# Whole 128x1024 softmax tiles and ternary weights on ScalarE in an attention and feed-forward kernel

## The chip, the cores and the metric

The kernel runs on one core of one Trainium2 chip. The metric is the device time of one launch in microseconds (us). Three runs of the kernel before gave 955.62, 957.46 and 958.99 us.

## The reference

The input x is 128 sequences of 32 tokens of width 512, so 4096 rows. Cut to what matters:

```python
# weights of the first projection: 512x512, ternary-like codebook with 128 entries, plus a LoRA product
wg = (weight + lora_delta).reshape(O, I // 128, 128); normalized = wg / exp(scale_log)
w_eff = (cb[searchsorted(thresholds, normalized)] - normalized + normalized) * exp(scale_log) + lora_delta
y = x @ w_eff.T
# attention: layer norm, 8-bit activations, ternary weights (scale = mean |w|), RoPE, 32 heads, 8 KV heads
w_t = clip(round(w / mean|w|), -1, 1) * mean|w|
q, k, v = bitlinear(norm, Wq), bitlinear(norm, Wk), bitlinear(norm, Wv)
attn = softmax(q k / sqrt(16)); x = x + bitlinear(attn @ v, Wo)
# second part: base projection plus 8 gated LoRA experts, RMS norm, 8-bit gated FFN of width 1376
Wgq, Wuq, Wdq = clip(round(W / (max_row|W| / 127)), -127, 127)
x = x + quant(silu(gate) * up) @ Wdq.T
```

## The kernel before, in words

**Two parts.** A front part prepares the weights once. The main part then works on 32 tiles of 128 rows. Four slots hold four tiles at a time, so there are 8 rounds of four tiles. Each engine (TensorE, VectorE, ScalarE, GpSimd, and SyncE, which issues the transfers) runs its own program, and semaphores join them. In the trace they are called PE (PEld for its weight loads), DVE, ACT, POOL and SP.

**The order of the main part** is written out by hand: the string `TURNS` names the slot whose next stage comes next, and all five engines walk through the same list (`rounds`). Inside one engine nothing overtakes: an instruction that waits holds everything behind it.

**The softmax of a tile.** The stage `scores` makes the 128x1024 scores in two PSUM banks and VectorE takes the maximum of every group of 32 (L730). The stage `softmax` subtracts the maxima (L726, two instructions of 128x512), and ScalarE takes the exponential of each half as soon as that half is there (L509). The stage `prob_T` transposes blocks of 32x32 on VectorE (L738, again by halves); then TensorE multiplies with V (L949, stages `pv0` and `pv1`), and VectorE sums the rows (L741).

**The front, by engine.**

- TensorE makes the LoRA product (L832), spreads the reciprocal group scales over the partitions (L836, from the diagonal that VectorE builds at L586), then the scales themselves (L841, from GpSimd's diagonal L353). Later it transposes the rounded rows of the feed-forward weights (L858 for gate and up, L878 for down), and spreads their scales (L869).
- VectorE builds the diagonal (L586), normalises the codebook (L589 to L592), adds the LoRA product to the weights (L599), normalises them (L603), finds the codebook value (L606 to L610), turns the sums of absolute values into the reciprocals of the ternary scales (L615, L617; semaphore `w_stats`), and finishes `w_eff` (L655 to L662; `w_eff_mid`). Then it takes the maximum, scale and reciprocal of every row chunk (L669, L671, L673; `f_scale`), eleven chunks of gate and up rows and four of down rows.
- ScalarE sums absolute values (L432 to L439), scales the ternary weights (L444), scales the cos and sin tables (L446, L447), takes the column means of `w_eff` (L451), and moves each transposed chunk out of PSUM (L457, `f_ev`; L471 and L473 for down).
- GpSimd rounds and clips the ternary weights (L359, then L362, four instructions each; `cast_ready` after the last), and only after that rounds the row chunks (L368, `f_round`) and the down chunks (L372).
- SyncE loads gate and up chunks into four buffers: chunk c may be loaded once chunk c-4 has been transposed (`f_T`). The loads of the four down chunks (L311) stand behind those of row chunks 7, 8, 9 and 10.

The row loop is therefore a ring: SP issues a chunk's loads (L294), VectorE takes its scales, GpSimd rounds it, TensorE transposes it, and SP may issue the next load into the same buffer.

```python
            for j, (src, _) in enumerate(ternary):
                pool.wait_ge(tern_scale, j + 1)
                nc.gpsimd.tensor_scalar(src, src, 1.0, MAGIC, ALU.min, ALU.add).then_inc(tern_round, 1)
```

The main part begins with TensorE's L904 (y = x w_eff), followed by ScalarE's L484 (its sum of squares), GpSimd's L382 and L384 (the reciprocal root), VectorE's L703 and so on.

Of the kernel before, what the change touches and what calls it, by code (L numbers as in the profile page):

```python
# [5 lines left out]
def adaln_attn_ffn_kernel(nc, d):  # L6
# [10 lines left out]
    NT, P, D = d["x_tok"].shape  # L17
    KC = D // P
# [27 lines left out]
    with ctx:  # L46
        def sb(name, shape, dt=f32):
            return ctx.enter_context(nc.sbuf_tensor(name, shape, dt))
# [20 lines left out]
        ident_bf = sb("ident_bf", [P, P], bf16)  # L69
        neg_half = sb("neg_half", [P, 1])  # L70
        eps = sb("eps", [P, 2])
        mask_h = sb("mask_h", [P, HALF])
# [101 lines left out]
        def phase(name, *ns):  # L174
            group, out, before = sems(name), [], 0
            for n in ns:
                out.append(Step(group, before, n, sum(ns)))
                before += n
            return out if len(out) > 1 else out[0]
# [10 lines left out]
        y_sq, yq, yqT, v_ev = phase("cond_act", 1, 1, 1, 1)  # L190
        k_ev, qT, s_exp, attT = phase("att_act", 1, 1, 2, 1)
        aq, aqT, o_ev, x1T_ok = phase("oproj_act", 1, 1, 1, 1)
# [4 lines left out]
        rope_step = phase("rope_step", 2)  # L197
        s_step, s_sum = phase("softmax_dve", 5, 2)
        a_step = phase("a_step", 5)
# [35 lines left out]
        def cols(ap, n):  # L235

            return ap.unsqueeze(2).to_broadcast([ap.shape[0], ap.shape[1], n])

        def rows(ap, n):

            return ap.unsqueeze(1).to_broadcast([ap.shape[0], n, ap.shape[1]])
# [38 lines left out]
        def _(sp):  # L280
# [21 lines left out]
            sp.dma_start(b_c2[:, :], d["c2_b"]).then_inc(ld["c2"], 16)  # L302
            for c in range(BUFS, FC):
                load_rows(c)
                q = c - (FC - KC)
                if q >= 0:
                    if q < 2:
                        sp.wait_ge(w_eff_mid, 1)
                    else:
                        sp.wait_ge(cast_ready, 4)  # L310
                    sp.dma_start(d_f[q], d["ffn_wd"][q]).then_inc(ld_d[q], 16)  # L311

# [20 lines left out]
        def _(pool):  # L333
            pool.dma_start(sl[:, 0:KC * KC], d["scale_log"]).then_inc(ld["sl"], 16)
            pool.dma_start(cbk[:, :], d["codebook"].to_broadcast([P, NCB])).then_inc(ld["cb"], 16)
            for v, n in ((ln_g, "ln_g"), (ln_b, "ln_b"), (rms_g, "rms_g")):
                pool.dma_start(v[:, :], d[n].to_broadcast([P, D])).then_inc(ld["vec"], 16)
            pool.dma_start(ids[:, :], d["ids"]).then_inc(ld["vec"], 16)
            nc.gpsimd.memset(v_m[:, :, :, :], 0.0).then_inc(v_zero, 1)
            nc.gpsimd.memset(neg_half[:, :], -0.5)  # L340
            nc.gpsimd.memset(eps[:, 0:1], 1e-5)
            nc.gpsimd.memset(eps[:, 1:2], 127.0 * 127.0 * 1e-6)
# [8 lines left out]
            pool.wait_ge(ld["consts"], 32)  # L351
            pool.wait_ge(prep, 2)
            nc.gpsimd.tensor_tensor(diag2.rearrange("p (j n) -> p j n", n=P), rows(ident, KC * KC),  # L353
                                    cols(sl[:, 0:KC * KC], P), ALU.mult).then_inc(diag2_ok, 1)

            pool.wait_ge(ste_ok, 1)
            for j, (src, _) in enumerate(ternary):
                pool.wait_ge(tern_scale, j + 1)
                nc.gpsimd.tensor_scalar(src, src, 1.0, MAGIC, ALU.min, ALU.add).then_inc(tern_round, 1)  # L359
            for j, (src, dst) in enumerate(ternary):  # L360
                pool.wait_ge(tern_round, j + 1)
                nc.gpsimd.tensor_scalar(dst, src, MAGIC - 1.0, -MAGIC, ALU.max, ALU.add).then_inc(cast_ready, 1)  # L362

# [58 lines left out]
        def _(act):  # L422
# [18 lines left out]

            act.wait_ge(w_stats, 1)
            for j, (src, _) in enumerate(ternary):
                A(src, src, ACT.Copy, scale=wrecip[:, j:j + 1]).then_inc(tern_scale, 1)  # L444
            for tab in (cos_t, sin_t):
                A(tab[:, 0:D], tab[:, 0:D], ACT.Copy, scale=wmean[:, 0:1])  # L446
                last = A(tab[:, D:QK], tab[:, D:QK], ACT.Copy, scale=wmean[:, 1:2])  # L447
            last.then_inc(tabs_ok, 1)
            act.wait_ge(w_eff_mid, 1)
            for c in range(KC):  # L450
                A(norm[:, c * D:(c + 1) * D], w_eff[:, c, :], ACT.Copy, scale=-1.0 / D, accum_out=w_mean[:, c:c + 1]).then_inc(w_mean_ok, 1)  # L451

            for c, n in enumerate(gu_rows):
                act.wait_ge(f_T, c + 1)
                for j, w in enumerate((w_gate, w_up)):
                    src = psum[2 * (c % BUFS) + j][:, 0:256].bitcast(i16).rearrange("p (k n) -> p k n", k=KC)[:, :, 0:n]
                    last = A(w[:, :, c * P:c * P + n], src, ACT.Copy, bias=-OFF)  # L457
                last.then_inc(f_ev, 1)

            def out_rows(r):  # L460
# [18 lines left out]
            def stage(s, k, it):  # L479
# [25 lines left out]
                if k == "softmax":  # L505
                    for j in range(2):
                        act.wait_ge(s_step.sem[s], s_step.done(it, j + 2))
                        p = prob[s][:, 512 * j:512 * (j + 1)]
                        A(p, p, ACT.Exp, scale=HD ** -0.5).then_inc(s_exp.sem[s], 1)  # L509
                if k == "pv1":  # L510
# [55 lines left out]
        def _(dve):  # L566
# [3 lines left out]
            def step(ins):  # L570

                n_prep[0] += 1
                ins.then_inc(prep, 1)
                dve.wait_ge(prep, n_prep[0])
# [12 lines left out]

            dve.wait_ge(ld["cb"], 16)
            step(V.tensor_reduce(cbx[:, 0:1], cbk[:, :], AX.X, ALU.max, apply_absolute_value=True))  # L589
            step(V.tensor_scalar(cbx[:, 1:2], cbx[:, 0:1], 1e-8, None, ALU.max))  # L590
            step(V.reciprocal(cbx[:, 2:3], cbx[:, 1:2]))
            step(V.tensor_scalar(cbk[:, :], cbk[:, :], cbx[:, 2:3], None, ALU.mult))  # L592

            dve.wait_ge(delta_mm, 1)
            dve.wait_ge(ld["w"], 16)
            for c in range(KC):
                dve.wait_ge(delta_ok, c + 1)
                part = wg[:, c * D:(c + 1) * D]
                last = V.scalar_tensor_tensor(part, psum[c][:, :], 0.5, part, ALU.mult, ALU.add)  # L599
            step(last)  # L600
            dve.wait_ge(bc_mm, 1)
            for c in range(KC):
# [95 lines left out]
            def stage(s, k, it):  # L698
# [12 lines left out]
                if k == "qkv":  # L711
# [10 lines left out]
                                           ALU.mult).then_inc(rope_step.sem[s], 1)  # L722
                def less_max(j):
                    sc = B[j].rearrange("p (h q) -> p h q", q=SEQ)
                    p = prob[s][:, 512 * j:512 * (j + 1)].rearrange("p (h q) -> p h q", q=SEQ)
                    V.tensor_tensor(p, sc, cols(smax[s][:, 16 * j:16 * (j + 1)], SEQ), ALU.subtract).then_inc(s_step.sem[s], 1)  # L726

                if k == "scores":
                    dve.wait_ge(s_mm.sem[s], s_mm.done(it))
                    V.tensor_reduce(smax[s], pair[s].rearrange("p (h q) -> p h q", q=SEQ), AX.X, ALU.max).then_inc(s_step.sem[s], 1)  # L730
                if k == "softmax":
                    dve.wait_ge(s_step.sem[s], s_step.done(it, 1))
                    less_max(0)
                    less_max(1)
                if k == "prob_T":
                    for j in range(2):
                        dve.wait_ge(s_exp.sem[s], s_exp.done(it, j + 1))
                        V.transpose(prob_T[s][:, 512 * j:512 * (j + 1)], prob[s][:, 512 * j:512 * (j + 1)]).then_inc(s_step.sem[s], 1)  # L738
                if k == "softmax_sum":
# [347 lines left out]
```

## Time and profile before

| | |
|---|---|
| median of 3 runs | 957.46 us (955.62 to 958.99) |
| the profiled execution | 957.01 us |
| its span in the trace | 955.2 us |
| TensorE busy | 813.2 us, 85% |
| VectorE busy | 725.5 us, 76% |
| ScalarE busy | 502.5 us, 53% |
| GpSimd busy | 541.6 us, 57% |
| first matmul of the main part (L904) | 116.58 us after the start |

The profiled execution took 1.8 us more than its span, and 0.45 us less than the median. All times of instructions are in us from the start of the span. A share of busy time is a mean over the front and the main part, which have different limits, so each is read from its own rows.

### The profile page before, as it was taken

To read this page: it belongs to the slowest core of one execution; us is meant where nothing else is said; L and a number is where in the kernel's file an instruction comes from. 1 tells how busy PE (TensorE), PEld (TensorE's weight loads), DVE (VectorE), ACT (ScalarE), POOL (GpSimd) and SP (SyncE) were. 2 spreads that over 40 slices of the span, in tenths; PEclk is the share of its full clock that TensorE was granted. 3 is DMA by queue.
4 is the path that set the end of the run, shared out by engine and by line. 5 is a ranking of instruction groups with operands and counts; after the bars stand their busy time and mean duration, and the time that the engine had idled before them with its cause. 6 is when DMAs were issued, how large, how long until landed. Compare 5 with 4: busy or idle time off the path is not lost.

```text
span 955.2 us, 19508 instructions
## 1 busy us (share of the span) xinstructions
PE 813.2 (85%) x7717; PEld 442.4 (46%) x7789; DVE 725.5 (76%) x1657; ACT 502.5 (53%) x1001; POOL 541.6 (57%) x535
## 2 busy tenths in 40 slices
PE   5203678999899989999899989998999999998995
PEld 2102335554455445544555455544554455445552
DVE  4963649876888678877887698868877788779774
ACT  3304435565456555654656555655555555555563
POOL 4396534477436753676437744575367535764375
PEclk9655779999999999999999999999999999999999
DMA  8206300002100220012001200012002200120001
GB/s 322 67 0 243 113 1 2 1 1 99 35 2 1 68 68 1 2 58 76 2 2 34 80 23 1 1 67 68 2 1 68 68 1 2 34 100 2 1 7 39
DMA packets 20539, 42.07 MB, mean 44 GB/s; under 512 B 2736, under 2 KB 3408, under 8 KB 20064
## 3 DMA queue, kind: packets, MB, share of 16 engines
q1 hardware_dynamic: 20112, 39.94, 12.1%
q8 instruction: 62, 1.02, 0.5%
q0 software_dynamic: 336, 0.88, 0.4%
q14 instruction: 29, 0.24, 0.1%
HBM read 32.42 MB, written 8.39 MB: 43 GB/s over the span
## 4 chain that ended last, share of the span: by engine, by line
PE 57%; DVE 17%; ACT 9%; POOL 9%; DMA 4%; issue 3%; SPq 0%; POOLq 0%; DVEq 0%
PE bank L972 10%; PE bank L904 10%; PE bank L989 9%; PE bank L892 5%; PE bank L949 4%; PE bank L1005 4%; PE bank L978 3%; PE bank L969 3%; PE bank L961 2%; ACT area L548 2%; PE bank L930 2%; DMA xT<-in_x_T 2%; POOL area L359 2%; DVE area L803 2%; DVE area L799 1%
## 5 line engine op out<-in xcount | busy, mean ns | idle before, releaser
L409 POOL TENSOR_TENSOR area<-area,up_s 128x512 f32<-128x512 f32 (+1 forms) x96 | 111.6, 1167 | 118.1 <-DVE area L799 117.8
L413 POOL TENSOR_TENSOR area<-area 128x512 f32<-128x512 f32 (+1 forms) x96 | 111.3, 1163 | 21.0 <-DVE area L803 17.5
L904 PE MATMUL bank<-w_eff,xT 128*128 128x512 f32 x256 | 115.8, 598 | 2.6 <-DMA xT<-in_x_T 1.4
L972 PE MATMUL bank<-w_c,area 128*128 128x512 f32 x256 | 115.1, 592 | 0.0
L548 ACT ACTIVATE area<-area,small 128x512 f32<-128x512 f32 (+1 forms) x96 | 65.1, 678 | 73.7 <-DVE area L799 73.7
L989 PE MATMUL bank<-w_up,work_bf 128*128 128x512 bf16 (+1 forms) x376 | 89.8, 357 | 4.3 <-DVE area L803 3.5
L989 PE MATMUL bank<-w_gate,work_bf 128*128 128x512 bf16 (+1 forms) x360 | 85.0, 356 | 6.4 <-ACT work_bf L544 5.5
L803 DVE SCALAR_TENSOR_TENSOR area<-area,bank 128x512 f32<-128x512 f32 (+1 forms) x96 | 60.5, 630 | 32.9 <-ACT area L548 32.9
L1005 PE MATMUL bank<-w_down,area 128*128 128x512 bf16 (+1 forms) x344 | 80.8, 383 | 5.2 <-ACT area L557 4.7
L799 DVE TENSOR_TENSOR area<-bank,gate_s 128x512 f32<-128x512 f32 (+1 forms) x96 | 60.2, 628 | 31.3 <-PE bank L989 31.2
L390 POOL TENSOR_TENSOR area<-area 128x640 f32<-128x640 f32 x32 | 49.3, 1542 | 54.6 <-DVE area L721 54.6
L904 PEld LDWEIGHTS bank<-w_eff,xT 128*128 128x128 f32 x256 | 47.1, 190 | 58.6 <-issue 48.9
L551 ACT ACTIVATE area<-area,small 128x1376 f32<-128x1376 f32 x32 | 46.2, 1443 | 45.8 <-DVE small L819 45.8
L393 POOL TENSOR_TENSOR area<-area,mask_h 128x512 f32<-128x512 f32 x32 | 33.3, 1041 | 61.3 <-ACT area L502 61.3
L972 PEld LDWEIGHTS bank<-w_c,area 128*128 128x128 f32 x256 | 46.3, 190 | 45.9 <-issue 45.9
L858 PE MATMUL bank<-ident_bf,xw 128*128 128x128 bf16 (+1 forms) x88 | 11.1, 307 | 57.6 <-POOL xw L368 57.6
L989 PEld LDWEIGHTS bank<-w_up,work_bf 128*128 128x128 bf16 x384 | 35.6, 98 | 46.7 <-DVE area L803 13.5
L517 ACT ACTIVATE xw<-xw,small 128x512 f32<-128x512 f32 x32 | 23.1, 723 | 63.3 <-DVE small L758 63.3
L387 POOL TENSOR_TENSOR xw<-xw,ln_b 128x512 f32<-128x512 f32 x32 | 40.7, 1272 | 26.4 <-DVE xw L703 26.4
L1005 PEld LDWEIGHTS bank<-w_down,area 128*128 128x128 bf16 (+1 forms) x352 | 33.7, 98 | 44.6 <-ACT area L557 6.0
L989 PEld LDWEIGHTS bank<-w_gate,work_bf 128*128 128x128 bf16 x384 | 34.2, 98 | 40.0 <-issue 10.1
L416 POOL TENSOR_TENSOR xw<-xw,x 128x512 f32<-128x512 f32 x32 | 40.8, 1275 | 15.3 <-DVE xw L822 15.3
(187 smaller groups left out, 1894.3 us busy)
## 6 DMA issues: line engine op xcount, KB each, us to landing
xT<-in_x_T SPq DMA_DIRECT2D x32, 256.0 KB, 2.8
xw<-in_x_tok SPq DMA_DIRECT2D x32, 256.0 KB, 2.9
out<-xw SPq DMA_DIRECT2D x32, 256.0 KB, 2.0
area<-in_ffn_wd SPq DMA_DIRECT2D x4, 688.0 KB, 6.4
xw<-in_ffn_wg SPq DMA_DIRECT2D x10, 256.0 KB, 4.0
xw<-in_ffn_wu SPq DMA_DIRECT2D x10, 256.0 KB, 4.9
area<-in_w_qkv SPq DMA_DIRECT2D x1, 1536.0 KB, 14.2
area<-in_w_cond SPq DMA_DIRECT2D x1, 1024.0 KB, 10.7
```

The lines of the kernel that those rows point to most:

```text
L390: nc.gpsimd.tensor_tensor(rope_c[s], rope_c[s], rope_s[s], ALU.add).then_inc(qk.sem[s], 1)
L409: nc.gpsimd.tensor_tensor(hid_u[s][:, lo:hi], hid_g[s][:, lo:hi], up_s[:, lo:hi], ALU.mult).then_inc(hid_ok.sem[s], 1)
L413: nc.gpsimd.tensor_tensor(hid_u[s][:, lo:hi], hid_u[s][:, lo:hi], hid_t[s][:, lo:hi], ALU.mult).then_inc(hid_ok.sem[s], 1)
L548: A(hid_t[s][:, lo:hi], hid_g[s][:, lo:hi], ACT.Tanh, scale=steps[s][:, 11:12]).then_inc(gu_tanh.sem[s], 1)
L551: A(hid_g[s], hid_u[s], ACT.Copy, scale=q_scale[s][:, 3:4], bias=MAGIC + OFF).then_inc(hq.sem[s], 1)
L799: V.tensor_tensor(hid_g[s][:, lo:hi], B[0][:, 0:hi - lo], gate_s[:, lo:hi], ALU.mult).then_inc(gu_sc.sem[s], 1)
L803: V.scalar_tensor_tensor(hid_t[s][:, lo:hi], hid_t[s][:, lo:hi], 1.0, B[1][:, 0:hi - lo], ALU.add, ALU.mult).then_inc(gu_sc.sem[s], 1)
L892: last = TR(dst[:, i * P:(i + 1) * P], src[:, i * P:(i + 1) * P], idn)
L904: last = MM(B[1][:, :], xT[s][:, c, :], w_eff[:, c, :], start=c == 0, stop=c == KC - 1)
L972: MM(B[0][:, :], x1T[s][:, c, :], w_c2[:, c, 0:D], start=c == 0, stop=False)
L989: last = MM(B[j][:, 0:hi - lo], work_bf[s][:, c, :], wt[:, c, lo:hi], start=c == 0, stop=c == KC - 1)
L1005: last = MM(B[0][:, :], hid_bf[s][0:n, f, :], w_down[0:n, f, :], start=f == 0, stop=f == FC - 1)
```

## The change

It has two parts. In the softmax, the subtraction, the exponential and the transposition each become one instruction over 128x1024. In the front, the ternary rounding and clipping move from GpSimd to ScalarE, as an addition of MAGIC and a Sign; the codebook steps of VectorE move behind the addition of the LoRA product; GpSimd's diagonal waits until VectorE's is done; the loads of the down chunks are issued earlier, two of them behind `w_eff_mid` and ahead of row chunk 4, two behind `cast_ready`; and ScalarE takes the column means after the sixth row chunk and scales the tables after the last.

```diff
+            def load_down(q):
+                sp.dma_start(d_f[q], d["ffn_wd"][q]).then_inc(ld_d[q], 16)
+            sp.wait_ge(w_eff_mid, 1)
+            load_down(0)
+            load_down(1)
+            load_rows(BUFS)
+            load_rows(BUFS + 1)
+            sp.wait_ge(cast_ready, 4)
+            load_down(2)
+            load_rows(BUFS + 2)
+            load_down(3)
-            for c in range(BUFS, FC):
+            for c in range(BUFS + 3, FC):
                 load_rows(c)
-                q = c - (FC - KC)
-                if q >= 0:
...
+            nc.gpsimd.memset(less_magic[:, :], -MAGIC)
...
+            pool.wait_ge(diag_ok, 1)
             nc.gpsimd.tensor_tensor(diag2.rearrange("p (j n) -> p j n", n=P), rows(ident, KC * KC),
...
-            pool.wait_ge(ste_ok, 1)
-            for j, (src, _) in enumerate(ternary):
-                pool.wait_ge(tern_scale, j + 1)
-                nc.gpsimd.tensor_scalar(src, src, 1.0, MAGIC, ALU.min, ALU.add).then_inc(tern_round, 1)
-            for j, (src, dst) in enumerate(ternary):
-                pool.wait_ge(tern_round, j + 1)
-                nc.gpsimd.tensor_scalar(dst, src, MAGIC - 1.0, -MAGIC, ALU.max, ALU.add).then_inc(cast_ready, 1)
...
             act.wait_ge(w_stats, 1)
+            act.wait_ge(c_ready, 1)
             for j, (src, _) in enumerate(ternary):
                 A(src, src, ACT.Copy, scale=wrecip[:, j:j + 1]).then_inc(tern_scale, 1)
-            for tab in (cos_t, sin_t):
...
-            act.wait_ge(w_eff_mid, 1)
-            for c in range(KC):
-                A(norm[:, c * D:(c + 1) * D], w_eff[:, c, :], ACT.Copy, scale=-1.0 / D, accum_out=w_mean[:, c:c + 1]).then_inc(w_mean_ok, 1)
+            for j, (src, _) in enumerate(ternary):
+                act.wait_ge(tern_scale, j + 1)
+                A(src, src, ACT.Copy, bias=MAGIC).then_inc(tern_round, 1)
+            for j, (src, dst) in enumerate(ternary):
+                act.wait_ge(tern_round, j + 1)
+                A(dst, src, ACT.Sign, bias=less_magic[:, 0:1]).then_inc(cast_ready, 1)
             for c, n in enumerate(gu_rows):
...
                 last.then_inc(f_ev, 1)
+                if c == 5:
+                    act.wait_ge(w_eff_mid, 1)
+                    for i in range(KC):
+                        A(norm[:, i * D:(i + 1) * D], w_eff[:, i, :], ACT.Copy, scale=-1.0 / D, accum_out=w_mean[:, i:i + 1]).then_inc(w_mean_ok, 1)
+            for tab in (cos_t, sin_t):
+                A(tab[:, 0:D], tab[:, 0:D], ACT.Copy, scale=wmean[:, 0:1])
+                last = A(tab[:, D:QK], tab[:, D:QK], ACT.Copy, scale=wmean[:, 1:2])
+            last.then_inc(tabs_ok, 1)
...
-                    for j in range(2):
-                        act.wait_ge(s_step.sem[s], s_step.done(it, j + 2))
-                        p = prob[s][:, 512 * j:512 * (j + 1)]
-                        A(p, p, ACT.Exp, scale=HD ** -0.5).then_inc(s_exp.sem[s], 1)
+                    act.wait_ge(s_step.sem[s], s_step.done(it, 2))
+                    A(prob[s], prob[s], ACT.Exp, scale=HD ** -0.5).then_inc(s_exp.sem[s], 1)
...
-                    less_max(0)
-                    less_max(1)
+                    V.tensor_tensor(prob[s].rearrange("p (h q) -> p h q", q=SEQ), pair[s].rearrange("p (h q) -> p h q", q=SEQ),
+                                    cols(smax[s], SEQ), ALU.subtract).then_inc(s_step.sem[s], 1)
                 if k == "prob_T":
-                    for j in range(2):
-                        dve.wait_ge(s_exp.sem[s], s_exp.done(it, j + 1))
-                        V.transpose(prob_T[s][:, 512 * j:512 * (j + 1)], prob[s][:, 512 * j:512 * (j + 1)]).then_inc(s_step.sem[s], 1)
+                    dve.wait_ge(s_exp.sem[s], s_exp.done(it))
+                    V.transpose(prob_T[s], prob[s]).then_inc(s_step.sem[s], 1)
```

The codebook steps (L589 to L592 with their wait on `ld["cb"]`) move unchanged from behind L586 to behind L600.

## Rows read from the trace of the kernel before

**Rows 1.** The chain of waits from 0 to 160 us: start, us, what.

```profile
38.99 17.94 POOL area L359 x4
...
68.16 7.08 POOL w_o L362
75.34 4.06 POOL xw L368 x6
79.44 1.05 PE bank L858 x8
...
88.93 1.05 PE bank L858 x8
...
116.58 3.69 PE bank L904 x8
```

**Rows 2.** VectorE's timeline in the front: start, us, engine, line, operation, count, idle before.

```profile
9.88 5.58 DVE L586 TENSOR_TENSOR area<-consts,sl 128x2048 f32<-128x2048 f32 x1
...
16.40 2.48 DVE L599 SCALAR_TENSOR_TENSOR area<-bank,area 128x512 f32<-128x512 f32 x4
21.83 2.48 DVE L603 TENSOR_TENSOR area<-area,bank 128x512 f32<-128x512 f32 x4 [2.94 <-PE bank L836]
...
32.22 0.18 DVE L617 RECIPROCAL wrecip<-wmean 128x4 f32<-128x4 f32 x1
...
36.60 2.29 DVE L656 TENSOR_TENSOR area<-area 128x2048 f32<-128x2048 f32 x1
...
41.45 4.21 DVE L662 TENSOR_TENSOR w_eff<-area 128x2048 f32<-128x2048 f32 x1
...
47.02 0.17 DVE L673 RECIPROCAL rec_s<-col_s 128x2 f32<-128x2 f32 x1
...
81.13 1.22 DVE L669 TENSOR_REDUCE col_s<-xw 128x2 f32<-128x1024 f32 x1 [16.82 <-DMA xw<-in_ffn_wu]
...
85.79 1.22 DVE L669 TENSOR_REDUCE col_s<-xw 128x2 f32<-128x1024 f32 x1 [0.38 <-DMA xw<-in_ffn_wu]
...
96.90 1.22 DVE L669 TENSOR_REDUCE col_s<-xw 96x2 f32<-96x1024 f32 x1 [2.02 <-DMA xw<-in_ffn_wu]
```

**Rows 3.** GpSimd's timeline, its diagonal.

```profile
9.71 3.61 POOL L353 TENSOR_TENSOR w_down<-consts,sl 128x2048 f32<-128x2048 f32 x1 [0.85 <-DVE sl L582]
```

**Rows 4.** ScalarE's timeline in the front.

```profile
0.73 1.28 ACT L427 ACT_TABLE_LOAD   x1 [0.73 <-PEq L1081]
...
32.43 5.12 ACT L444 ACTIVATE area<-area,wrecip 128x2048 f32<-128x2048 f32 x4 [9.05 <-DVE wrecip L617]
...
106.12 1.36 ACT L471 ACTIVATE w_down<-bank 128x512 bf16<-128x512 int16 x3 [4.37 <-PE bank L878]
```

**Rows 5.** SyncE's queue: the first load of row chunk 4.

```profile
77.89 0.33 SPq L294 DMA_DIRECT2D xw<-in_ffn_wg  x1
```

**Rows 6.** Busy time of each engine in one stretch, with granted clock, DMA share and GB/s.

```profile
80.00:90.00 10.00, 4.62 (x37) 3.29 (x34) 6.29 (x12) 4.60 (x9) 5.63 (x10) 0.50 0.98 347
```

**Rows 7.** VectorE's timeline in one round of the main part.

```profile
345.48 1.29 DVE L726 TENSOR_TENSOR area<-bank,small 128x512 f32<-128x512 f32 x2
346.87 1.31 DVE L738 STREAM_TRANSPOSE area<-area 128x512 f32<-128x512 f32 x2
...
353.47 0.69 DVE L751 TENSOR_TENSOR xw<-bank,small 128x512 f32<-128x512 f32 x1 [0.43 <-PE bank L892]
...
383.17 1.30 DVE L738 STREAM_TRANSPOSE area<-area 128x512 f32<-128x512 f32 x2 [0.38 <-ACT area L509]
```

**Rows 8.** Groups by line and shape in the main part: busy, mean ns, idle before.

```profile
L730 DVE TENSOR_REDUCE small<-bank 128x32 f32<-128x1024 f32 x32 | 38.7, 1211 | 0.0
...
L509 ACT ACTIVATE area<-area 128x512 f32<-128x512 f32 x64 | 38.3, 627 | 19.7 <-DVE area L726 19.7
...
L557 ACT ACTIVATE area<-bank 128x768 bf16<-128x768 int16 x32 | 25.7, 802 | 9.9 <-PE bank L998 9.9
...
L557 ACT ACTIVATE area<-bank 128x512 bf16<-128x512 int16 x32 | 19.0, 594 | 0.0
```

More of the change, by code:

```diff
@@ L70, in adaln_attn_ffn_kernel @@
         neg_half = sb("neg_half", [P, 1])
+        less_magic = sb("less_magic", [P, 1])
         eps = sb("eps", [P, 2])
@@ L190, in adaln_attn_ffn_kernel @@
         y_sq, yq, yqT, v_ev = phase("cond_act", 1, 1, 1, 1)
-        k_ev, qT, s_exp, attT = phase("att_act", 1, 1, 2, 1)
+        k_ev, qT, s_exp, attT = phase("att_act", 1, 1, 1, 1)
         aq, aqT, o_ev, x1T_ok = phase("oproj_act", 1, 1, 1, 1)
@@ L197, in adaln_attn_ffn_kernel @@
         rope_step = phase("rope_step", 2)
-        s_step, s_sum = phase("softmax_dve", 5, 2)
+        s_step, s_sum = phase("softmax_dve", 3, 2)
         a_step = phase("a_step", 5)
@@ L302, in _ @@
             sp.dma_start(b_c2[:, :], d["c2_b"]).then_inc(ld["c2"], 16)
-            for c in range(BUFS, FC):
-                load_rows(c)
-                q = c - (FC - KC)
-                if q >= 0:
[L307 to L311, printed above, removed]
+            def load_down(q):
[10 more added lines that the diff above has]
+            for c in range(BUFS + 3, FC):
+                load_rows(c)
             def stage(s, k, it):
@@ L442, in _ @@
             act.wait_ge(w_stats, 1)
+            act.wait_ge(c_ready, 1)
             for j, (src, _) in enumerate(ternary):
                 A(src, src, ACT.Copy, scale=wrecip[:, j:j + 1]).then_inc(tern_scale, 1)
-            for tab in (cos_t, sin_t):
-                A(tab[:, 0:D], tab[:, 0:D], ACT.Copy, scale=wmean[:, 0:1])
-                last = A(tab[:, D:QK], tab[:, D:QK], ACT.Copy, scale=wmean[:, 1:2])
-            last.then_inc(tabs_ok, 1)
-            act.wait_ge(w_eff_mid, 1)
-            for c in range(KC):
-                A(norm[:, c * D:(c + 1) * D], w_eff[:, c, :], ACT.Copy, scale=-1.0 / D, accum_out=w_mean[:, c:c + 1]).then_inc(w_mean_ok, 1)
+            for j, (src, _) in enumerate(ternary):
[4 more added lines that the diff above has]
+                A(dst, src, ACT.Sign, bias=less_magic[:, 0:1]).then_inc(cast_ready, 1)
             for c, n in enumerate(gu_rows):
@@ L586, in _ @@
             V.tensor_tensor(diag3, rows(ident, KC * KC), cols(sl[:, KC * KC:2 * KC * KC], P), ALU.mult).then_inc(diag_ok, 1)
[L588 to L592, printed above, removed]
             dve.wait_ge(delta_mm, 1)
@@ L600, in _ @@
             step(last)
+            dve.wait_ge(ld["cb"], 16)
+            step(V.tensor_reduce(cbx[:, 0:1], cbk[:, :], AX.X, ALU.max, apply_absolute_value=True))
+            step(V.tensor_scalar(cbx[:, 1:2], cbx[:, 0:1], 1e-8, None, ALU.max))
+            step(V.reciprocal(cbx[:, 2:3], cbx[:, 1:2]))
+            step(V.tensor_scalar(cbk[:, :], cbk[:, :], cbx[:, 2:3], None, ALU.mult))
             dve.wait_ge(bc_mm, 1)
@@ L722, in stage @@
                                            ALU.mult).then_inc(rope_step.sem[s], 1)
[L723 to L726, printed above, removed]
                 if k == "scores":
```

## The prediction

> **What bounds the kernel now.** I read first the chain of waits over the first 160 us, then the timelines of the engines it names, then one round of the main part. The chain [rows 1] shows that the front hangs on GpSimd for a long stretch: from 38.99 us on, four ternary roundings, then four clippings, and only at 75.34 the first row chunk. That is 36.35 us in which the row chunks, loaded and scaled already, wait. Behind it stands the ring of loads: the third transposition ends at 80.49, chunk 6, whose loads that releases, is taken up by VectorE at 85.79 [rows 2], the seventh transposition ends at 89.98 [rows 1], and chunk 10 is taken up at 96.90 [rows 2]. From there it is 19.68 us to the first matmul of the main part at 116.58 [rows 1]. The main part takes the other 839 us. There TensorE is busiest, and the softmax work of VectorE lies on the path in some of the four turns of a round only: in one turn VectorE goes from the subtraction to the transpositions at once, in another it stands 0.38 us for the exponential [rows 7]. So the two parts of the change have to be priced separately: the front by its chain, the softmax by its turns.
>
> **The front, step by step.**
> *Diagonals.* VectorE's L586 takes 5.58 us, while GpSimd's L353 runs from 9.71 to 13.32 [rows 2, 3]. An operation of the same size and two SBUF inputs, L656, takes 2.29 [rows 2], so 3.29 us of L586 is waiting for GpSimd. With GpSimd held back, L586 ends at 12.17 instead of 15.46, and TensorE's spreading, which took from 15.46 to 21.83 [rows 2], ends at 18.54. GpSimd's diagonal moves to 12.2 to 15.8 and is wanted only after L603, at 21.0. The codebook steps (0.94 us, from 15.46 to 16.40) and L599 (2.48) hide under that spreading, where VectorE stood 2.94 us [rows 2]; without this cover they would cost 0.94. L599 needs the weights, which were there at 16.40, without a wait; if they came only then, L603 would start at 19.8 and 1.3 of the gain would be lost. Taken: -3.3, so the ternary reciprocals (L617) come at 29.1 instead of 32.4.
> *w_eff.* L662 takes 4.21 next to GpSimd's rounding and 2.29 without it [rows 2]: -1.9. The first row scale, ready at 47.19 [rows 2], is ready at 42.0.
> *Ternary weights.* On ScalarE the four scalings take 5.12 [rows 4]. The addition and the Sign have the same shapes, so I take 5.12 each: 29.1 + 15.4 = 44.5 for the last cast. ScalarE had nothing else there: tables and means are moved away. GpSimd's first row rounding goes from 75.34 to 42.1, -33.2: the 36.35 us of ternary work fall out, and the time for which it was covered by VectorE comes back as 3.1 of waiting.
> *Row chunks 0 to 3.* They were ready in advance and went at GpSimd's 1.35 each (4.06 for three, rows 1). Now they go at VectorE's pace, 1.21 + 0.17 + 0.17 and gaps, some 1.6, and up to 1.9 where its small operations meet GpSimd's. I take 1.9, since L586 and L662 show that operations of the two engines do hold each other up: third scale 45.8, with 1.35 of GpSimd and 1.05 of TensorE [rows 1] the third transposition ends at 48.2 instead of 80.49, -32.3. SP has by then passed its wait for the cast (44.5), with 3.7 us to spare; if that cover fails, row chunk 6 and all behind it are late by the difference.
> *The ring.* Chunk 6 took 5.3 us from release to arrival and 4.19 from there to its transposition. Now one down chunk is issued ahead of it and two others before chunk 4, against none ahead of it before, but the issues are spread wider; I keep 5.3: arrival 53.5, transposition 57.7. Chunk 10 took 6.92, behind three down chunks. The least trip seen is that of chunk 4, 77.89 to 81.13, 3.24 us [rows 2, 5]. Four down chunks (128x1376) and seven row chunks (two of 128x512, the last of 96 rows) in f32 are 6.4 MB by their shapes; at 347 GB/s [rows 6] from 40.4 on they take 18.3 us, to 58.7, so the queue is nearly empty when chunk 10 is issued. I take 3.5: arrival 61.2 instead of 96.90, **-35.7**. Ends: chunk 10 at the old 6.92 gives -32.3; chunk 6 at the least trip as well gives -37.8.
> *The end of the front.* The 19.68 us stay. The table scaling (2x640 columns; L444 takes 5.12 us for 5120 columns [rows 4], so some 1.3 and the starts of four instructions, under 2) lies in the 4.37 us that ScalarE stands before L471 [rows 4]. The means (2048 columns, so 2.1 and up to 2.6 with their sums) delay the release of the seventh chunk's PSUM, which TensorE needs for the eleventh only, 7 us later; uncovered they would cost 2.6.
>
> **The main part.** One subtraction over 1024 has a neighbour in L730, 1.21 over 1024 from PSUM [rows 8], against 1.29 for the two halves [rows 7]: -0.08. For the transposition no row shows 1024; 1.22, by the same neighbour, against 1.31 [rows 7], with no gain as the other end. The exponential: L557 takes 0.594 for 512 and 0.802 for 768, so 512 more columns cost 0.416, and 0.627 + 0.416 = 1.04 [rows 8]. A tile's chain was 345.48 to 348.18, 2.70 us, since the halves overlapped. It becomes 1.21 + 1.04 + 1.22 and two hand-overs of 0.05: 3.57, **+0.87 per tile**. How much reaches the end is told by the turns. In the turn at 345.48 the next thing on the path is the wait for TensorE at 353.47, with 0.43 to spare; I take +0.05. Where other VectorE work stands between subtraction and transposition (two turns) the longer exponential is hidden, and in one of these the two VectorE pieces lie on the chain and save 0.16. In the turn at 383.17 the transposition comes 0.6 later, and the scaling of the gate product behind it too; I take half, +0.3, since TensorE has one P V product in between. Sum +0.19 a round, eight rounds, **+1.5**. Ends: -0.16 on all 32 tiles, -5.1; +0.87 on all 32, +27.8.
>
> **Sum.** 957.0 (the profiled execution; its span is 955.2) - 35.7 + 1.5 = **922.8**. The median was 0.45 above that execution, so I say 923.
>
> A rule that speaks against the change is about functions: the kernel has one table load, 1.28 us at the start [rows 4], and Copy, Abs, Square, Tanh and Exp all run without another. The Trainium skill, "ScalarE: Activation LUTs", section "What ACT_TABLE_LOAD costs", says that every switch to a different set of functions costs about 2.66 us, load and drain together. By that, a Sign outside the active set would mean two switches, 5.3 us, and the sum would be some 2 us higher.
>
> **The rivals.**
> *A, the ring pays.* The down chunks now stand ahead of row chunks 4 and 6 on one queue; if they delay them in full, chunk 6 and chunk 10 keep or lengthen their old trips. For it: the DMA share was 0.98 in that stretch [rows 6]. Against: two of them are issued 4 us before chunk 4. Gain 32.3 less 1: 957.0 - 31.3 + 1.5 = 927.
> *B, more comes back.* The front gains 37.8 and the loop saves 0.16 on every second tile, 2.6: 957.0 - 37.8 - 2.6 = 917. For it: VectorE is on the chain in some turns. Against: the 0.38 wait in rows 7, which must grow.
> *C, the main part loses more.* Half of the tiles show the whole 0.87: 13.9, so 935. For it: one turn in four already waits for the exponential.
> *D, slower than before.* The whole exponential starts 0.6 later and holds what stands behind it on ScalarE, and TensorE waits for that as well as for the transposition: 0.87 + 0.6 = 1.47 on each tile, 47 us, 957.0 - 35.7 + 47 = 968. It decides from 35.7 / 32 = 1.12 us per tile on, over the whole of the lengthened chain. Against: TensorE is in long matmuls in at least two of the turns.
> *E, a function table is changed.* Two loads of 1.28 at least [rows 4] ahead of and behind the Signs, the cast at 47.1, the next PSUM releases later: 925. This is the case of the page named above, and so far the rows show a single load for five functions.
> *F, the change doesn't do what it says*: the front hangs on something hidden under GpSimd's 36 us, for example the loads of the second part's weights, issued long before. It would take back a part; I count it into A.
>
> **How the numbers follow.** Forecast (front 34.5 to 37, main part -1 to +5) 0.62; A 0.12; B 0.08; C 0.09; D 0.03; E 0.06. The range takes in the forecast, A, B's near half and E, and leaves out most of C and D: 915 to 933. No change within 0.3% (about what a measurement of this kernel can tell from no change, 2.9 us) needs a loss of 33 to 39 us in the main part, 0.01. Faster 0.96, slower 0.03, which is D.
>
> **What would show it.** In the changed profile: L586 at about 2.3 us and the spreading behind it from 12.2; `w_eff_mid` about 5 us earlier; ScalarE's three passes of 5.1 us from 29; GpSimd's first row rounding at 42; chunk 10 taken up near 61 and the first matmul of the main part near 81; one table load. In the main part: 1.2, 1.04 and 1.2 us for the three whole operations, VectorE's wait before the transposition longer (0.4 to 1 us in two turns of four), and a round of the main part longer by some tenths only. The prediction is wrong if the main part's first matmul comes after 85 us, or if a round grows by more than 1 us.

## The result and the profile after

The changed kernel takes **925.27 us** (median of 4 runs, 924.54 to 927.01) against 957.69 for the kernel before (4 runs): a ratio of 0.9666, 95% interval 0.9643 to 0.9689, so 32 us or 3.3% less. The profiled execution took 927.01 us with a span of 925.2. The forecast was 923.

Busy time hardly tells why. The first view is the page's first part, of the changed kernel:

```profile
PE 816.2 (88%) x7717; PEld 442.2 (48%) x7789; DVE 704.9 (76%) x1593; ACT 507.5 (55%) x977; POOL 504.7 (55%) x528
```

GpSimd has lost 37 us of busy time, VectorE 21, and ScalarE has gained 5. But VectorE's loss is mostly waiting that had counted as work. Beyond L586 and L662 [rows 2], two small operations show it in the kernel before. Each ran beside a ternary operation of GpSimd over 2048 columns and ended as that one ended:

```profile
49.95 7.00 DVE L671 TENSOR_SCALAR col_s<-col_s 128x2 f32<-128x2 f32 x1
...
58.30 5.81 DVE L671 TENSOR_SCALAR col_s<-col_s 128x2 f32<-128x2 f32 x1
```

In the changed kernel's front their counterparts take 0.33 us. VectorE's timeline there (start, us, engine, line, operation):

```profile
10.40 2.29 DVE L592 TENSOR_TENSOR area<-consts,sl 128x2048 f32<-128x2048 f32 x1
13.99 2.48 DVE L599 SCALAR_TENSOR_TENSOR area<-bank,area 128x512 f32<-128x512 f32 x4 [1.30 <-DMA area<-in_w_cond]
...
19.56 2.48 DVE L609 TENSOR_TENSOR area<-area,bank 128x512 f32<-128x512 f32 x4 [2.05 <-PE bank L836]
...
39.18 2.29 DVE L668 TENSOR_TENSOR w_eff<-area 128x2048 f32<-128x2048 f32 x1
...
42.84 0.17 DVE L679 RECIPROCAL rec_s<-col_s 128x2 f32<-128x2 f32 x1
...
47.53 0.33 DVE L677 TENSOR_SCALAR col_s<-col_s 128x2 f32<-128x2 f32 x1
...
56.08 1.22 DVE L675 TENSOR_REDUCE col_s<-xw 128x2 f32<-128x1024 f32 x1 [1.43 <-DMA xw<-in_ffn_wu]
...
59.06 1.22 DVE L675 TENSOR_REDUCE col_s<-xw 128x2 f32<-128x1024 f32 x1 [1.36 <-DMA xw<-in_ffn_wu]
...
63.95 1.20 DVE L675 TENSOR_REDUCE col_s<-xw 96x2 f32<-96x1024 f32 x1
```

The diagonal takes 2.29 us where it took 5.58, and the last step of `w_eff` 2.29 where it took 4.21 [rows 2]. The first row scale is ready at 43.01 instead of 47.19. VectorE takes up row chunk 6 at 56.08, chunk 7 at 59.06 and chunk 10 at 63.95 (96.90 before, rows 2). It did not wait for chunk 10's transfer.

ScalarE's timeline in the same front has the table load and the ternary work, namely the scaling, the addition of MAGIC, and the Sign, which the view splits over two lines.

```profile
0.72 1.28 ACT L428 ACT_TABLE_LOAD   x1 [0.72 <-PEq L1081]
...
30.16 5.12 ACT L446 ACTIVATE area<-area,wrecip 128x2048 f32<-128x2048 f32 x4 [6.70 <-DVE wrecip L623]
35.19 4.73 ACT L449 ACTIVATE area<-area 128x2048 f32<-128x2048 f32 x4
39.83 3.21 ACT L452 ACTIVATE w_qkv<-area,less_magic 128x2048 bf16<-128x2048 f32 x3
42.94 1.99 ACT L452 ACTIVATE w_o<-area,less_magic 128x2048 bf16<-128x2048 f32 x1
```

GpSimd's timeline in the changed kernel's front, its first row rounding:

```profile
43.11 1.36 POOL L369 TENSOR_SCALAR xw<-xw,rec_s 128x512 f32<-128x512 f32 x2 [26.64 <-DVE rec_s L679]
```

And the chain of waits over the first 110 us (start, us, what), where 47.89 is the third transposition, and chunk 7's transfer now stands behind it:

```profile
12.75 6.72 PE bank L836 x8
...
47.89 1.05 PE bank L858 x8
...
50.05 1.70 SPq L306
...
52.29 6.74 DMA xw<-in_ffn_wu
59.06 1.23 DVE col_s L675
...
83.94 3.69 PE bank L904 x8
```

GpSimd begins its row chunks at 43.11 instead of 75.34 [rows 1], after 26.64 us of idleness. The main part begins at 83.94 instead of 116.58: **-32.6 us**. The rest of the span takes 841.3 us (925.2 - 83.9) against 838.6: **+2.6**. In the main part, groups by line and shape (busy, mean ns, idle before) show what became of the halves [rows 8]:

```profile
L738 DVE STREAM_TRANSPOSE area<-area 128x1024 f32<-128x1024 f32 x32 | 39.8, 1243 | 21.6 <-ACT area L515 21.6
L734 DVE TENSOR_TENSOR area<-bank,small 128x1024 f32<-128x1024 f32 x32 | 38.9, 1215 | 0.5
...
L515 ACT ACTIVATE area<-area 128x1024 f32<-128x1024 f32 x32 | 33.8, 1057 | 32.6 <-DVE area L734 31.5
```

In the kernel before, the transpositions have this group:

```profile
L738 DVE STREAM_TRANSPOSE area<-area 128x512 f32<-128x512 f32 x64 | 41.6, 689 | 3.8 <-ACT area L509 3.0
```

VectorE stood idle 3.8 us ahead of the transpositions, and now 21.6 us, in three turns of four.

### The profile page after: what moved, and what is told of

Read it like the earlier page. It is cut to its first block, busy times and chain, and to the rows that moved or that the text cites. A ratio compares the mean times of both kernels' runs of the same rounds, so it can differ in the third digit from the quotient of the medians.

```text
span 925.2 us, 19413 instructions
## 1 busy us (share of the span) xinstructions
PE 816.2 (88%) x7717; PEld 442.2 (48%) x7789; DVE 704.9 (76%) x1593; ACT 507.5 (55%) x977; POOL 504.7 (55%) x528
## 3 DMA queue, kind: packets, MB, share of 16 engines
q1 hardware_dynamic: 20112, 39.94, 12.3%
## 4 chain that ended last, share of the span: by engine, by line
PE 46%; DVE 28%; ACT 12%; issue 5%; POOL 5%; DMA 2%; SPq 1%; POOLq 0%; DVEq 0%
PE bank L904 11%; PE bank L989 8%; PE bank L972 6%; PE bank L1005 4%; PE bank L978 3%; DVE area L734 3%; DVE small L731 3%; PE bank L892 3%; ACT area L554 3%; PE bank L949 3%; ACT area L515 3%; DVE area L803 2%; DVE area L799 2%; DVE xw L751 2%; DVE small L753 2%
## 5 line engine op out<-in xcount | busy, mean ns | idle before, releaser
L410 POOL TENSOR_TENSOR area<-area,up_s 128x512 f32<-128x512 f32 (+1 forms) x96 | 111.3, 1163 | 121.6 <-DVE area L799 121.2
L414 POOL TENSOR_TENSOR area<-area 128x512 f32<-128x512 f32 (+1 forms) x96 | 110.9, 1160 | 21.4 <-DVE area L803 17.8
L904 PE MATMUL bank<-w_eff,xT 128*128 128x512 f32 x256 | 115.6, 598 | 1.9 <-DMA xT<-in_x_T 1.0
L803 DVE SCALAR_TENSOR_TENSOR area<-area,bank 128x512 f32<-128x512 f32 (+1 forms) x96 | 60.5, 630 | 32.8 <-ACT area L554 32.8
L904 PEld LDWEIGHTS bank<-w_eff,xT 128*128 128x128 f32 x256 | 47.0, 190 | 57.9 <-issue 49.0
L989 PEld LDWEIGHTS bank<-w_up,work_bf 128*128 128x128 bf16 x384 | 34.9, 98 | 50.3 <-DVE area L803 18.9
L738 DVE STREAM_TRANSPOSE area<-area 128x1024 f32<-128x1024 f32 x32 | 39.8, 1243 | 21.6 <-ACT area L515 21.6
L515 ACT ACTIVATE area<-area 128x1024 f32<-128x1024 f32 x32 | 33.8, 1057 | 32.6 <-DVE area L734 31.5
## 6 DMA issues: line engine op xcount, KB each, us to landing
area<-in_w_cond SPq DMA_DIRECT2D x1, 1024.0 KB, 10.8
```

The source lines that it names most:

```text
L410: nc.gpsimd.tensor_tensor(hid_u[s][:, lo:hi], hid_g[s][:, lo:hi], up_s[:, lo:hi], ALU.mult).then_inc(hid_ok.sem[s], 1)
L414: nc.gpsimd.tensor_tensor(hid_u[s][:, lo:hi], hid_u[s][:, lo:hi], hid_t[s][:, lo:hi], ALU.mult).then_inc(hid_ok.sem[s], 1)
L515: A(prob[s], prob[s], ACT.Exp, scale=HD ** -0.5).then_inc(s_exp.sem[s], 1)
L803: V.scalar_tensor_tensor(hid_t[s][:, lo:hi], hid_t[s][:, lo:hi], 1.0, B[1][:, 0:hi - lo], ALU.add, ALU.mult).then_inc(gu_sc.sem[s], 1)
L904: last = MM(B[1][:, :], xT[s][:, c, :], w_eff[:, c, :], start=c == 0, stop=c == KC - 1)
L989: last = MM(B[j][:, 0:hi - lo], work_bf[s][:, c, :], wt[:, c, lo:hi], start=c == 0, stop=c == KC - 1)
```

## The experiments

A few measures recur. The *round* is the time from slot 0's maximum of the scores (L730) to its next, of which a trace has seven; I give the lowest of the seven, which repeats well, and their mean. Within a round the maxima come in the order of slots 0, 1, 3, 2, and a slot's *stretch* runs from its maximum to the next one in that order. The *first scale* is the start of the first row reciprocal. *Chunk 10* counts from that start until VectorE takes the chunk up. The time is a median of 4 to 12 runs; the last four columns are of one execution each, and so is the time of the last three kernels.

| kernel | time, us | ratio to before (95%) | first scale | chunk 10 | first L904 | round, lowest / mean |
|---|---|---|---|---|---|---|
| before | 957 to 959 | 1 | 47.0 | +49.9 | 116.6 | 101.82 / 102.21 |
| changed | 925.27 | 0.9666 (0.9643 to 0.9689) | 42.8 | +21.1 | 83.9 | 102.06 / 102.37 |
| changed, again | 925.87 | 0.9680 (0.9655 to 0.9706) | 40.8 | +21.3 | 81.5 | 102.08 / 102.48 |
| new front, halves | 923.43 | 0.9629 (0.9604 to 0.9654) | 41.2 | +20.7 | 81.4 | 101.85 / 102.16 |
| old front, whole | 961.28 | 1.0032 (1.0015 to 1.0049) | 46.6 | +50.9 | 116.6 | 102.07 / 102.54 |
| down chunks last | 923.56 | 0.9637 (0.9611 to 0.9662) | 41.4 | +19.3 | 81.0 | 102.07 / 102.44 |
| ternary on GpSimd | 955.07 | 0.9968 (0.9954 to 0.9981) | 42.7 | +48.7 | 111.3 | 102.08 / 102.50 |
| both diagonals at once | 927.98 | 0.9694 (0.9667 to 0.9721) | 44.0 | +21.4 | 84.7 | 102.08 / 102.67 |
| halves, down chunks last | 921.96 | 0.9627 (0.9599 to 0.9655) | 41.1 | +20.9 | 82.3 | 101.81 / 102.13 |
| down chunks at the old place | 928.14 | 0.9697 (0.9672 to 0.9722) | 41.7 | +23.8 | 85.5 | 102.06 / 102.42 |
| slot 2 halves, rest whole | 920.65 | 0.9608 (0.9582 to 0.9634) | 41.7 | +18.9 | 79.7 | 101.70 / 102.19 |
| subtraction alone whole | 926.64 | one run | 42.3 | +21.4 | 83.6 | 101.94 / 102.45 |
| transposition alone whole | 925.26 | one run | 41.8 | +21.1 | 82.7 | 102.00 / 102.38 |
| slot 2 whole, rest halves | 930.29 | one run | 43.5 | +20.9 | 84.1 | 102.18 / 102.82 |

The median of before was 958.04, 957.33 and 959.42 beside the three groups of runs, so only ratios, or kernels of one group, are set against each other.

**1. New front, softmax by halves.** The softmax part of the change is undone:

```diff
-                    act.wait_ge(s_step.sem[s], s_step.done(it, 2))
-                    A(prob[s], prob[s], ACT.Exp, scale=HD ** -0.5).then_inc(s_exp.sem[s], 1)
+                    for j in range(2):
+                        act.wait_ge(s_step.sem[s], s_step.done(it, j + 2))
+                        p = prob[s][:, 512 * j:512 * (j + 1)]
+                        A(p, p, ACT.Exp, scale=HD ** -0.5).then_inc(s_exp.sem[s], 1)
```

(and the subtraction and transposition likewise).

> The new front with the softmax by halves as before. My theory: the front carries all of the gain and the whole-tile softmax costs 2 to 4 us in the main part, since a round grew from 101.8 to 102.3 us. So the front ends at 83.9 us as in the changed kernel, the rest takes 838.6 us as in the kernel before, and the time is 922 to 924 us, 0.963 of before. Rival (the whole tiles cost nothing, the 2.6 us are scatter between executions): 925 to 926 us, a round of 102.3 us here too.

It took 923.43 us, 0.9629, 34.6 us below the 958.04 beside it, and the round is back at 101.85. The front is the whole gain, and more. My numbers for its two stretches were off. The front ended at 81.4 and not 83.9, for the most part because the changed kernel's profiled execution had reached its first scale late (more on this below). The rest took 840.8 us and not 838.6, though its seven rounds took 715.1 us together, against 715.5 before and 716.6 in the changed kernel. So the rest of one execution tells less than its rounds.

**2. Old front, whole-tile softmax.** The same edit the other way round, on the kernel before.

> The old front with the whole-tile softmax. My theory: the front ends at 116.6 us, and the main part takes 2 to 4 us more than the 838.6 before, so 959.5 to 961.5 us, 1.002 to 1.004 of before, with VectorE standing about 1.1 us ahead of the transposition in two turns of four. Rival (whole tiles neutral): 957.5 us. Rival (fewer VectorE instructions help): under 956 us.

961.28 us against 958.04, 1.0032 with an interval clear of 1: the whole tiles cost 3.2 us by themselves, with 1.4 to 4.7 inside the interval. The front stays at 116.6. The round is 102.07, as in the changed kernel. So the two parts of the change add up without touching each other, and the second is a loss. The two rivals, neutral and helpful, fall.

**3. Down chunks 2 and 3 behind all row chunks.**

```diff
-            sp.wait_ge(cast_ready, 4)
-            load_down(2)
-            load_rows(BUFS + 2)
-            load_down(3)
-            for c in range(BUFS + 3, FC):
+            for c in range(BUFS + 2, FC):
                 load_rows(c)
+            sp.wait_ge(cast_ready, 4)
+            load_down(2)
+            load_down(3)
```

> The changed kernel with the loads of down chunks 2 and 3 behind all row chunks. My theory: in the changed kernel row chunk 7 was late (released at 50.6, taken up at 59.06 us) because SyncE issued down chunks 2 and 3 ahead of it, and chunks 8 to 10 then followed back to back on VectorE. Here chunk 7 is taken up at 54 to 57 us, chunk 10 at 60 to 62 instead of 63.95, the first matmul of the main part comes 2 to 3.5 us earlier than at 83.9, and the time is 922 to 923.5 us. Rival (the ring is bound by VectorE and GpSimd per chunk, not by the queue): chunk 10 at 63.5 to 64, time 925 us.

SyncE's queue in the changed kernel shows down chunk 2 issued ahead of chunk 6's loads (48.96 and 49.33), and down chunk 3 ahead of chunk 7's:

```profile
48.13 0.43 SPq L306 DMA_DIRECT2D area<-in_ffn_wd  x1
...
49.33 0.68 SPq L295 DMA_DIRECT2D xw<-in_ffn_wu  x1
50.05 1.70 SPq L306 DMA_DIRECT2D area<-in_ffn_wd  x1
51.79 0.46 SPq L295 DMA_DIRECT2D xw<-in_ffn_wg  x1
```

The issue of down chunk 3 took 1.70 us, where 0.43 is usual, and chunk 7's loads lie behind it. The long issue by itself did not make chunk 7 late: in the repeat of the changed kernel the same issue took 0.92 us, and chunk 7 came no earlier (16.4 us after the first scale, against 16.2). With the down chunks last, VectorE's timeline is:

```profile
53.74 1.20 DVE L674 TENSOR_REDUCE col_s<-xw 128x2 f32<-128x1024 f32 x1
...
58.75 1.22 DVE L674 TENSOR_REDUCE col_s<-xw 128x2 f32<-128x1024 f32 x1 [1.37 <-DMA xw<-in_ffn_wu]
...
60.74 1.22 DVE L674 TENSOR_REDUCE col_s<-xw 96x2 f32<-96x1024 f32 x1 [0.36 <-DMA xw<-in_ffn_wu]
```

Chunk 7 is taken up at 53.74, 12.3 us after the first scale instead of 16.2, and chunk 10 at +19.3 instead of +21.1. But the edit moved down chunk 2 as well, and chunk 6 gained too: it was taken up 10.8 us after the first scale instead of 13.2. So the run doesn't tell the delay of chunk 7 from that of chunk 6; the changed kernel's own trace does, in the section on the prediction.

The two later kernels that have this order have chunk 10 at +20.9 and +18.9. Those with the changed order and the ternary work on ScalarE lie between +20.7 and +21.4. So the new order is worth from nothing to 2.5 us at chunk 10. The time, 0.9637, cannot be told from the changed kernel's 0.9666 and 0.9680, whose intervals overlap with it. The delay of both chunks is shown, and its worth in the total is not settled.

**4. Ternary weights back on GpSimd.** Diagonals, load order and whole tiles stay as changed; the eight ScalarE instructions go, and GpSimd has its eight of before behind `ste_ok`.

> The changed kernel with the ternary rounding and clipping back on GpSimd, at their old place in its program; diagonals, load order and whole-tile softmax as changed. My theory: GpSimd's 36 us are what bounded the front, so the first row rounding comes at about 73 us instead of 43.1, the front ends about 30 us later, and the time is 953 to 957 us. Rival (the earlier loads of the down chunks carried a large part): 935 to 945 us.

```profile
34.67 17.92 POOL L368 TENSOR_SCALAR area<-area 128x2048 f32<-128x2048 f32 x4 [18.98 <-DVE area L664]
52.67 11.08 POOL L371 TENSOR_SCALAR w_qkv<-area 128x2048 bf16<-128x2048 f32 x3
63.83 7.08 POOL L371 TENSOR_SCALAR w_o<-area 128x2048 bf16<-128x2048 f32 x1
```

955.07 us, 0.9968. This GpSimd timeline is the one of before, 4.3 us earlier. The first row rounding comes at 71.00 (73 expected), the main part at 111.3. Set against the changed kernel, this one move is worth 27 to 30 us (111.3 less 83.9 and 81.5), all but a few us of the total. The rival, that the earlier loads carried a large part, falls.

**5. The changed kernel again, and both diagonals at once** (the wait `pool.wait_ge(diag_ok, 1)` taken out, as before).

> The changed kernel again, beside the next three, as their measure. Its front varied with the start of an execution (the constants' landing and the time of TensorE's first spreading), so I expect 923 to 927 us, and a round of the main part at its most frequent value of 102.1 us.

> The changed kernel without GpSimd's wait for VectorE's diagonal, so that both diagonals are built at once as before. My theory: L586's counterpart takes 5.6 us again instead of 2.3, the spreading starts 3.3 us later, everything behind it is 3.3 us later, and the time rises by 3.3 us to about 928.5. Rival (the weights' landing at 13.8 us or the idle time of VectorE takes it up): under 1.5 us more.

The repeat took 925.87. Without the wait, VectorE's diagonal takes 5.58 us again. In both traces it starts at 9.58. The first scale then comes at 44.0 against 40.8, chunk 10 at the same distance from it, and the first L904 at 84.67 against 81.46: 3.2 us later at each point, as expected, 3.29 being the length of the collision. The median is 2.1 us above the repeat's where 3.3 was expected, and the two intervals (0.9694 and 0.9680) overlap, so the time alone doesn't show the gain; the traces do.

**6. Halves, and the down chunks last.** Edits 1 and 3 together.

> The changed kernel with the softmax by halves and with down chunks 2 and 3 loaded behind all row chunks. My theory: both gains add up, 2 us in the main part and 1 to 2 in the front, so 921 to 922.5 us, a round of 101.8 us. Rival: the ring's gain is lost again before the main part (as the first matmul came only 0.4 us earlier than in the run with halves), 923 us.

921.96 us, 0.9627, no better than the halves alone (0.9629). The rival fits better: chunk 10 came at +20.9, against +20.7 with halves alone, and the first L904 at 82.3, against 81.4. Chunk 6 again came early, but chunk 10 was taken up 5.8 us after its release, having waited for its own transfer.

**7. All four down chunks at the old place**, behind row chunks 7 to 10.

> The changed kernel with all four down chunks loaded at their old place, behind row chunks 7, 8, 9 and 10. My theory: the bytes bound the last chunks, since 2.8 MB more then stand between 50 us and the last arrival, so chunk 10 is taken up 1.5 to 3.5 us later than with the early loads, and the time rises by 1.5 to 3 us. Rival (the ring's credits bound it, not the bytes): no difference, or even 1 us less, because row chunk 7 is no longer behind a down chunk.

928.14 us, 2.3 above the repeat beside it (0.9697 against 0.9680, with intervals that overlap), with chunk 10 at +23.8 against +21.3. The bytes count: at chunk 10 the changed order is worth 2.5 us against the old one. Which of the two early and the two later down chunks gives them was not taken apart. In sum the front's parts are 27 to 30 (ternary), 3.2 (diagonal), 2.5 (loads), against a whole of 32.6 (changed kernel) or 35.1 (its repeat). The moves of the codebook steps, the column means and the tables were not run alone.

**8. One operation whole at a time.** Two kernels with the changed front, one with the subtraction alone whole, one with the transposition alone.

> The changed front, only the subtraction whole, exponential and transposition by halves. A look at the rounds of the main part, whose most frequent value is 101.8 us with all three by halves and 102.1 with all three whole. My theory: the loss comes from the overlap of the exponential with its neighbours, and a whole subtraction delays the transposition by half an operation only, so a round stays within 0.1 of 101.8 to 101.9 us. Rival (the subtraction's wait makes the loss): 102.1 us.

> The changed front, only the transposition whole, subtraction and exponential by halves. My theory: the transposition then waits for the second exponential, and in the turn whose gate product stands behind it (slot 2) this costs most of the 0.25 us: a round of 102.0 to 102.1 us. Rival: 101.8 us.

The lowest rounds are 101.94 and 102.00, against 101.82 for halves and 102.07 for whole. Both expectations hold roughly; the subtraction's is 0.04 above its mark, and counted from slot 2 the transposition's lowest round is 101.95. More telling is the lowest stretch of slot 2, from its maximum to slot 0's next: 66.32 us with halves, 66.37 with the subtraction whole, 66.53 with the transposition whole, 66.69 with all whole.

**9. Whole tiles by slot.** Slot 2 by halves and the rest whole, on the order of experiment 3; and slot 2 alone whole, the rest by halves.

```diff
+        WHOLE = (0, 1, 3)
...
+                    if s in WHOLE:
+                        dve.wait_ge(s_exp.sem[s], s_exp.done(it))
+                        V.transpose(prob_T[s], prob[s]).then_inc(s_step.sem[s], 1)
+                    else:
+                        for j in range(2):
```

> Slots 0, 1 and 3 with the whole-tile softmax, slot 2 by halves, on the changed front with down chunks 2 and 3 loaded last. My theory: slot 2 alone loses (0.3 to 0.4 us a round from its maximum to the next slot's), slot 3 gains 0.15, the others nothing. So a round at 101.65 to 101.75 us, and the time 921 to 922 us, at or below every other version. Rival (the loss is spread over the turns): a round of 102.0 us, 923.5 us.

> The changed front, slot 2 with the whole-tile softmax, the other three by halves. My theory: the whole loss is in slot 2, so a round at 102.15 to 102.25 us, above the 102.1 of all four whole. Rival (the loss is spread): 101.85 to 101.95 us.

The first took **920.65 us**, 0.9608, the fastest of all by its median, though its interval overlaps with that of the halves. Its round is 101.70, below that of the kernel before. The second has a lowest round of 102.18, above the 102.1 of all four whole as expected; its one execution took 930.29 us. TensorE's timeline in slot 2's turn shows the place. In the changed kernel:

```profile
353.29 1.04 PE L989 MATMUL bank<-w_gate,work_bf 128*128 128x512 bf16 x4
354.52 1.04 PE L989 MATMUL bank<-w_up,work_bf 128*128 128x512 bf16 x3 [0.20 <-DVE area L803]
```

And with slot 2 by halves:

```profile
349.32 1.04 PE L1028 MATMUL bank<-w_gate,work_bf 128*128 128x512 bf16 x4
350.19 1.03 PE L1028 MATMUL bank<-w_up,work_bf 128*128 128x512 bf16 x4
```

The second group follows 0.87 us after the first there, and 1.23 in the changed kernel, 0.36 more, as much as slot 2's stretch grew. Ahead of it, on VectorE in the changed kernel:

```profile
351.17 1.25 DVE L738 STREAM_TRANSPOSE area<-area 128x1024 f32<-128x1024 f32 x1 [1.12 <-ACT area L515]
352.33 0.65 DVE L799 TENSOR_TENSOR area<-bank,gate_s 128x512 f32<-128x512 f32 x1
```

VectorE waits 1.12 us for the exponential (0.38 before, rows 7), then transposes, and only then scales the gate product, whose tanh and product TensorE's next matmuls wait for. In the other direction, slot 3 gains: from its maximum to slot 2's it is 12.53 us whole and 12.68 by halves.

## Why the prediction came out as it did

**The front's cause** was right: the chain named GpSimd's 36.35 us, and putting just these back returned 27 to 30 us.

**The diagonals**: -3.29 taken, 3.2 shown by experiment 5. **L662**: 1.92 taken, 4.21 to 2.29 measured. **The ternary work on ScalarE**: 5.12 each taken, 5.1, 4.7 and 5.1 measured (5.20 for the Signs as the timeline groups them), and the last cast came in time. **VectorE's pace**: 1.9 per chunk taken, 1.69 measured (42.84 to 44.53); the short scaling took 0.34 instead of 0.17 beside GpSimd.

**The ring is the term that was mis-sized.** The forecast had chunk 10 at 61.2 and the first matmul of the main part near 81, a gain of 35.7 at chunk 10; the profiled execution gave 63.95 and 83.94, a gain of 33.0 and then 32.6. Two causes make up the 2.75 us at chunk 10; the smaller terms nearly cancel (0.3 and 0.25 less, 0.45 more):

- *An execution's own start*, 1.0 us. The diagonal began at 10.40 instead of 9.88 and the spreading took 6.7 us instead of the 6.2 taken over, so the first scale was ready at 43.0, not 42.0. In the repeat the spreading took 5.5 us; the granted clock was 1.00, the upper level of 2.4 GHz, in both stretches, and what makes the difference is not known. In the other kernels with the new front and the held-back diagonal, the first scale came between 40.8 and 43.5.
- *Chunk 6's trip*, 1.8 us. The step that failed is "I keep 5.3", the trip of the kernel before, where no down chunk stood ahead. The third transposition ended at 48.94, and chunk 6 was taken up at 56.08, 7.14 us later, with down chunk 2 ahead of it and down chunk 3 right behind. In the four kernels where neither stood there it took 4.3 to 4.7. The steps around it held: the third transposition came 6.1 us after the first scale against 6.4 by the forecast; chunk 6's transposition ended 4.2 us after the take-up; and chunk 10's transfer landed at 63.50, 2.84 us after its issue at 60.66 (rows below). That trip of 3.25 us from the release is a little under the 3.5 taken. VectorE, busy with chunks 7 to 9 one behind the other since 59.06, took chunk 10 up 0.45 us after it had landed. So chunk 7, though it came late, cost 0.45 us at most; the chain of waits goes through it only because its wait ended last.

SyncE's queue, and the transfers issued between 60.5 and 61 us with their size and time to landing:

```profile
60.66 0.43 SPq L295 DMA_DIRECT2D xw<-in_ffn_wu  x1
...
xw<-in_ffn_wu SPq DMA_DIRECT2D x1, 192.0 KB, 2.8
```

What the down chunks do shows best in the two trips side by side, each from the end of the transposition that releases the load to VectorE's taking up (us):

| order of the loads | chunk 6 | chunk 10 | both |
|---|---|---|---|
| forecast | 5.3 | 3.5 | 8.8 |
| changed; its repeat; with halves | 7.1; 7.3; 6.7 | 3.7; 3.8; 3.8 | 10.8; 11.1; 10.4 |
| down chunks 2 and 3 last (3, 6, 9) | 4.7; 4.7; 4.3 | 4.4; 5.8; 4.3 | 9.0; 10.5; 8.6 |
| down chunks at the old place (7) | 4.6 | 9.0 | 13.6 |

The delay follows the bytes: what is taken from ahead of one chunk lies ahead of another. This was rival A's mechanism for chunk 6, where the trip grew, and not for chunk 10, where it shrank; A's price was 4.4 us, and 1.8 was paid.

**The main part** was sized at +1.5 and measured +3.2 in experiment 2. A round grew by 0.25 at its lowest and by 0.2 to 0.5 in the mean, against +0.19 forecast. The durations were right to 0.02 us (1.22, 1.06 and 1.24, against 1.21, 1.04 and 1.22). So were the turns, nearly: slot 2 was given +0.3, and its stretch went from 66.33 to 66.69; one of two turns was given -0.16, without a name for it, and slot 3's stretch went from 12.68 to 12.53. Slot 1's went from 11.73 to 11.77, where nothing was forecast. What the other rounds lose beyond the lowest was not followed up; it also varies between executions of the same kernel.

**Luck in the number.** Against the forecast's 922.8 the profiled execution took 927.0 us: 2.75 from chunk 10, 0.3 from the end of the front and 1.1 from the rest. The median came out at 925.27, nearer to the forecast of 923, as that execution was the slowest of the four.

**The other rivals.** B (more comes back) would have needed a shorter trip of chunk 6 and a gain in the loop, and D (slower) 1.12 us per tile; the main part lost 0.1 per tile. C would have needed 13.9 us. E (a change of the function table): the changed kernel has one table load, as before, so a Sign needs none next to Copy, Abs, Square, Tanh and Exp; the price that the Trainium skill, "ScalarE: Activation LUTs", section "What ACT_TABLE_LOAD costs", puts on a switch did not arise. F has no support: nothing hidden under GpSimd's stretch took its place.

## What to carry to other kernels

When one engine's block falls off a chain, price the ring behind it anew, load by load: don't keep a transfer's old time when bytes have been put ahead of it. And where a chain of waits names one chunk as the late one, look when the others had landed: here chunk 7 was named and was worth 0.45 us, chunk 6 was worth 1.8. Merging two halves into one instruction saves little, here 0.07 us each on VectorE, and gives up the overlap between engines, here 0.6 to 0.9 us of a tile; do it only in those turns of the order where nothing that another engine waits for stands behind it. And a part of a change should be run alone: here one part gave 34 us and the other took 3 of them back.

## What the runs showed of the hardware

- GpSimd's operations with a minimum or maximum in them (L359, L362) took 3.5 us per 1000 columns (17.93 for 5120), its scaling and rounding of the row chunks (L368) 1.3 (0.68 for 512). ScalarE did its two steps in 0.9 and 1.0 (4.73 and 5.10 for 5120). The two GpSimd operations differ in more than the minimum, and no run took them apart, so what makes the difference stays open.
- A two-input VectorE operation beside a GpSimd operation was held: 5.58 against 2.29 us, and 2.29 again when GpSimd waited for it, which paid although GpSimd then ended later.
- A small TENSOR_SCALAR of VectorE on 128x2 took 7.00 us beside GpSimd's ternary rounding of 2048 columns and 5.81 beside its clipping of as many, each until GpSimd's instruction ended. Beside the roundings of 512 columns it took 0.17 and 0.26, and VectorE's reductions over 1024 columns kept their 1.20 us beside either. What decides this, the traces don't show.
- Issuing a transfer from SyncE took 0.33 to 0.45 us as a rule and more when several large ones were outstanding: 1.70 for down chunk 3 in the changed kernel, 0.92 in its repeat. The traces don't show what it waited for.
